# Twenty slots for the final row gathers of a two-layer graph network, in place of a ring of four

## The chip, the cores and the metric

The kernel runs on one core of a Trainium2 chip. The metric is the device time of one execution in microseconds (us), as the median of several runs; less is better. A core has a matrix engine (PE), a vector engine (DVE), a scalar engine (ACT), a general engine (POOL) and a synchronising engine (SP), each with its own instruction stream. They meet only at semaphores. DMA transfers are issued by SP and by POOL and carried out by 16 DMA engines; a transfer adds 16 to its semaphore when all of it has landed.

## The reference

The program computes two layers of a graph network on 1250 nodes of 512 features. Each layer has a neighbourhood average, an attention part and a feed-forward part. The change touches only the end of the last feed-forward part, a mixture of 16 experts of which each token uses two:

```python
dispatch, combine, loss = top2_gating(x, w_gating)
expert_inputs = jnp.einsum('bnd,bnec->ebcd', x, dispatch)
hidden = jax.nn.relu(jnp.einsum('ebcd,edh->ebch', expert_inputs, w1))
expert_outputs = jnp.einsum('ebch,ehd->ebcd', hidden, w2)
output = jnp.einsum('ebcd,bnec->bnd', expert_outputs, combine)
...
x = x + _L1_ffn_ref(_layernorm(x, axis=-1)[None], L1_ffn_w_gating, L1_ffn_w1, L1_ffn_w2)[0]
return x
```

For each of the 1250 tokens the last step takes two rows of expert outputs (512 floats each), weighs each with its gate and adds both to x.

## The kernel before

The 1250 tokens lie as NT = 10 tiles of TP = 125 tokens, a token per partition. The order of the work is written out by hand: there is a block per engine, and the engines wait for each other on named semaphores. The last part runs like this.

POOL scatters the normed tokens (tile XN) to the DRAM table `slots_in`, with 20 indirect DMAs of 125 rows (L641, one for each tile and each of the two choices), issued in a row with no wait between them. The 16 experts then run one after another: SP loads an expert's 312 slots (XE), PE transposes them and multiplies twice, ACT and DVE evacuate the results, and SP stores the expert's outputs (EO) to the DRAM table `slots_out` (L471).

When both semaphores of the output stores (`outs_stored`) are full, POOL gathers the rows back, with 20 indirect DMAs of 125 rows of 2 KB each (L652). Gather n belongs to tile n // 2 and to choice n % 2. It lands in slot n % 4 of the tile GATHER, a ring of four slots with four semaphores `gathered`. So gather n, from n = 4 on, first waits until DVE has used gather n - 4. DVE runs one instruction for each gather (L1838): X = GATHER * gate + X. The first of a tile's two adds raises `half_added`, the second `y_ready`. SP waits for `y_ready` and stores the finished tile of X to the output (L491, ten stores of 250 KB). At the very end SP waits until all ten stores have landed (`stored`, shown by the profile under L123).

The tile XN (20480 bytes in each partition) is last read by the scatters; its neighbour XK in the layout (also 20480 bytes) holds the experts' transposed inputs XET until the last expert's first product.

Of the kernel before, what the change touches and what calls it, by code (L numbers as in the profile page):

```python
# [22 lines left out]
F32, F16, I32 = mybir.dt.float32, mybir.dt.float16, mybir.dt.int32  # L23
ALU, ACT, AX = mybir.AluOpType, mybir.ActivationFunctionType, mybir.AxisListType
ds = bass.ds

N, D, E = 1250, 512, 41250
TP, NT = 125, 10
# [92 lines left out]
def gps_two_layers(nc, t, out):  # L121
    ctx = ExitStack()
    with ctx:  # L123
# [11 lines left out]
        def at(name, shape, dt, where, offset=0):  # L135
            return nc.alloc_sbuf_tensor_at(name, shape, dt, offset=start[where] + offset)
# [4 lines left out]
        X = at("X", [TP, NT, D], F32, "X")  # L141
        XN = at("XN", [TP, NT, D], F32, "XN")
# [3 lines left out]
        AT = at("AT", [TP, 2, NT, N], F16, "AT")  # L146
# [66 lines left out]
        HTMP = at("HTMP", [128, 2, 2 * CAP], F32, "AT")  # L213
        HH = at("HH", [128, 2, 2, 2, CAP], F16, "AT", 4992)
        EO = at("EO", [CT, 2, 3, D], F32, "AT", 9984)
        GATHER = at("GATHER", [TP, 4, D], F32, "AT", 22272)
        ROUTE = at("ROUTE", [TP, 12, NT, NE], F32, "AT", 30464)
        CARRY = at("CARRY", [TP, NT + 1, 2 * NE], F32, "AT", 38144)
        MASK = at("MASK", [TP, NT, 2, NE], F16, "AT", 39584)
# [6 lines left out]
        slots_out = nc.dram_tensor("slots_out", [SLOTS, D], F32).ap()  # L226
# [46 lines left out]
        def sem(name):  # L273
            return ctx.enter_context(nc.semaphore(name))
# [60 lines left out]
        def plan(eng, T):  # L335

            lo = eng.value_load(PLANI[0:1, 0, T:T + 1], min_val=0, max_val=ER)
            n = eng.value_load(PLANI[0:1, 1, T:T + 1], min_val=1, max_val=(ER + SEG) // SEG + 1)
            before = eng.value_load(PLANI[0:1, 2, T:T + 1], min_val=0, max_val=NT * ((ER + SEG) // SEG + 1))
            return lo, n, before  # L340
# [13 lines left out]
            sem(n) for n in ("zero_made", "zero_stored", "scattered", "slots_high", "relu_high", "relu_low"))  # L354
        slots_loaded = [sem(f"slots_loaded{n}") for n in range(2)]
        outs_stored = [sem(f"outs_stored{n}") for n in range(2)]
        gathered = [sem(f"gathered{n}") for n in range(4)]
        half_added, y_ready = sem("half_added"), sem("y_ready")

        prescaled, expert_prescaled = sem("prescaled"), sem("expert_prescaled")  # L360
# [135 lines left out]
        def _(pool):  # L496
            g = nc.gpsimd
# [64 lines left out]
            for T in range(NT):  # L562
                _, n, before = plan(pool, T)
                acc = ACCI[T % 2]
                if T >= 2:
                    bk.filled(pool, "counts_T", 2, T - 2)
                own.step(g.memset(acc[:, :, :], 0))
                with pool.Fori(0, n) as i:
                    pool.wait_ge(lohi_ready, before + i + 4)
                    pool.wait_ge(acc_added, before + i + 2)  # L570
                    g.tensor_tensor(acc[:, :, :], acc[:, :, :], LH[:, :, :], ALU.add).then_inc(acc_added, 1)  # L571
                pool.wait_ge(acc_added, before + n + 2)

                ones = acc[:, :, ONE_COL:ONE_COL + 1]
                own.step(g.tensor_tensor(ones[:, 0, :], ones[:, 0, :], ones[:, 1, :], ALU.add))
                g.tensor_copy(DEG[:, T:T + 1], ones[:, 0, :]).then_inc(deg_ready, 1)
                pool.wait_ge(deg_ready, T + 1)
                g.tensor_copy(ACC[T % 2][:, :, :], acc[:, :, :]).then_inc(counts_float, 1)
# [59 lines left out]
            for c in range(2):  # L638
                pool.wait_ge(places_ready, c + 1)
                for i in range(NT):  # L640
                    g.indirect_dma_start(out=slots_in, out_offset=bass.IndirectOffsetOnAxis(ap=SIDX[:, c, i:i + 1], axis=0),  # L641
                                         in_=XN[:, i, :], in_offset=None).then_inc(scattered, 16)
# [4 lines left out]
            for u in range(2):  # L647
                pool.wait_ge(outs_stored[u], 16 * (NE // 2))
            for n in range(2 * NT):
                if n >= 4:  # L650
                    pool.wait_ge(half_added if n % 2 == 0 else y_ready, (n - 4) // 2 + 1)
                g.indirect_dma_start(out=GATHER[:, n % 4, :], out_offset=None, in_=slots_out,  # L652
                                     in_offset=bass.IndirectOffsetOnAxis(ap=GIDX[:, n % 2, n // 2:n // 2 + 1], axis=0))\
                 .then_inc(gathered[n % 4], 16)


        @block.scalar
# [287 lines left out]
        def _(pe):  # L945
# [122 lines left out]
            for T in range(NT):  # L1068
                _, n, before = plan(pe, T)
                with pe.Fori(0, n) as i:  # L1070
                    pe.wait_ge(seg_int, before + i + 1)
                    for j in range(SEG):
                        if j % SHARE == SHARE - 1:
                            pe.wait_ge(act_onehot_ready, (before + i) * (SEG // SHARE) + (j // SHARE + 2))
                        else:
                            pe.wait_ge(onehot_ready, (before + i) * PER_SEG + (j - j // SHARE + j // BATCH + 2))
                        for h in range(2):
                            last = te.matmul(PS[:, ds((before + i) % 2 * 2 + (4 + h), 1), 0:HW].rearrange("p a c -> p (a c)"),  # L1078
                                             ONEHOT_D[:, j // BATCH, j % BATCH, :], ONEHOT_S[:, j % RING, h * HW:(h + 1) * HW],
                                             start=(j == 0), stop=(j == SEG - 1))  # L1080
                        last.then_inc(onehot_free, 1)
                if T:
                    counts_transposes(T - 1)
# [211 lines left out]
        def _(dve):  # L1295
            v = nc.vector
# [193 lines left out]
            for T in range(NT):  # L1490
                lo, n, before = plan(dve, T)
# [234 lines left out]
            K = [TOK[:, n, :] for n in range(12)]  # L1726
# [105 lines left out]
            for i in range(NT):  # L1832
                for c in range(2):
                    n = 2 * i + c
                    dve.wait_ge(gathered[n % 4], 16 * (n // 4 + 1))
                    if c:
                        dve.wait_ge(half_added, i + 1)
                    v.scalar_tensor_tensor(X[:, i, :], GATHER[:, n % 4, :], K[2 + c][:, i:i + 1], X[:, i, :], ALU.mult, ALU.add)\  # L1838
                     .then_inc(y_ready if c else half_added, 1)


# [28 lines left out]
```

## Time and profile before

| | |
|---|---|
| time, median of 3 runs | 1446.61 us |
| the three runs | 1443.68, 1446.61, 1447.22 us |
| span of the profiled execution, first to last instruction | 1444.7 us |
| busy: PE, DVE, ACT, POOL | 74%, 54%, 33%, 29% of the span |
| last add of DVE starts | 1439.58 us |

The page of the profile gives no other time for the profiled execution than its span. It lies within the three runs' times and 1.9 us below their median. All times below that name a moment are counted in us from the start of that span. The busy shares are averages over the whole program; during the last 50 us only POOL, DVE, SP and the DMA engines do anything.

### The profile page before, as it was taken

To read this page: it belongs to the slowest core of one execution; us is meant where nothing else is said; L and a number is where in the kernel's file an instruction comes from. 1 tells how busy PE (TensorE), PEld (TensorE's weight loads), DVE (VectorE), ACT (ScalarE), POOL (GpSimd) and SP (SyncE) were. 2 spreads that over 40 slices of the span, in tenths; PEclk is the share of its full clock that TensorE was granted. 3 is DMA by queue.
4 is the path that set the end of the run, shared out by engine and by line. 5 is a ranking of instruction groups with operands and counts; after the bars stand their busy time and mean duration, and the time that the engine had idled before them with its cause. 6 is when DMAs were issued, how large, how long until landed. Compare 5 with 4: busy or idle time off the path is not lost.

```text
span 1444.7 us, 18526 instructions
## 1 busy us (share of the span) xinstructions
PE 1071.2 (74%) x5660; PEld 657.1 (45%) x5660; DVE 784.6 (54%) x1284; ACT 471.2 (33%) x717; POOL 417.0 (29%) x249
## 2 busy tenths in 40 slices
PE   1978766666658886599999979999879712887830
PEld 1545633333334453245555645555576511555520
DVE  4395489999983366255541254130545551566633
ACT  1434056666651202154430032123212101444510
POOL 2462044343440000244420064130000243243433
PEclk9998968888778998799999989999989755899975
DMA  4300000000002000821110001010000026677545
GB/s 133 107 30 22 23 0 1 1 0 1 1 1 87 22 0 0 305 66 44 47 56 5 0 1 59 30 59 0 29 1 1 30 74 165 176 216 227 178 113 154
DMA packets 62154, 89.01 MB, mean 62 GB/s; under 512 B 9905, under 2 KB 30005, under 8 KB 61967
## 3 DMA queue, kind: packets, MB, share of 16 engines
q1 hardware_dynamic: 53132, 77.92, 17.3%
q0 software_dynamic: 8960, 10.29, 2.7%
q8 instruction: 36, 0.59, 0.2%
q14 instruction: 26, 0.21, 0.1%
HBM read 56.90 MB, written 31.25 MB: 61 GB/s over the span
## 4 chain that ended last, share of the span: by engine, by line
PE 53%; DVE 16%; issue 13%; ACT 7%; DMA 5%; POOL 3%; DVEq 1%; ACTq 0%; SPq 0%; POOLq 0%
PE PS L954 33%; PE PS L1105 6%; PE PS L1078 5%; DVE ONEHOT_S L1504 3%; DMA GATHER<-slots_out,GIDX 2%; PE PS L1235 2%; PE PS L1128 2%; POOL slots_in L641 2%; DMA STG<-in_L_mix_WkT_dram 2%; DVE XET L1802 1%; ACT AWAY L767 1%; ACT W L900 1%; ACT ONEHOT_S L770 1%; DVE QW L1402 1%; ACT XET L913 1%
## 5 line engine op out<-in xcount | busy, mean ns | idle before, releaser
L1078 PE MATMUL PS<-ONEHOT_S,ONEHOT_D 128*128 128x314 f16 x720 | 150.9, 369 | 87.1 <-DVE ONEHOT_S L1504 70.4
L954 PE MATMUL PS<-XT,GU 128*128 128x416 f16 (+1 forms) x792 | 145.6, 343 | 13.9 <-POOL WD L592 13.9
L1078 PEld LDWEIGHTS PS<-ONEHOT_S,ONEHOT_D 128*128 128x128 f16 x720 | 75.6, 116 | 161.1 <-issue 65.8
L954 PE MATMUL PS<-W,XT 128*125 128x512 f16 x600 | 138.9, 392 | 7.7 <-DVE XN L1568 4.7
L1504 DVE TENSOR_SCALAR ONEHOT_S<-IOTA_S,SRC,SRCV 128x626 f16<-128x626 f16 x280 | 140.4, 561 | 0.2 <-PE PS L1078 0.2
L954 PEld LDWEIGHTS PS<-XT,GU 128*128 128x128 f16 x792 | 77.7, 98 | 86.8 <-issue 28.4
L954 PEld LDWEIGHTS PS<-W,XT 128*125 (+1 forms) x600 | 84.7, 142 | 60.7 <-issue 16.7
L571 POOL TENSOR_TENSOR ACCI<-ACCI,LH 125x1256 int32<-125x1256 int32 x20 | 64.6, 3228 | 135.1 <-DVE LH L1488 135.1
L630 POOL TENSOR_TENSOR W<-STG,W 128x2048 f16<-128x2048 f32 x16 | 65.3, 4083 | 113.9 <-ACT W L900 113.9
L586 POOL TENSOR_TENSOR QUANT<-TERN,QUANT 128x1536 f32<-128x1536 f16 x11 | 34.4, 3125 | 209.3 <-DVE TERN L1557 209.3
L1105 PE MATMUL PS<-AT,XK 125*128 125x416 f16 (+1 forms) x480 | 87.2, 344 | 4.2 <-issue 4.2
L533 POOL TENSOR_TENSOR W<-STG,W 128x2048 f16<-128x2048 f32 x11 | 44.8, 4074 | 144.9 <-ACT W L666 144.9
L954 PE MATMUL PS<-XET,W 128*128 128x312 f16 x384 | 64.1, 333 | 28.9 <-DVE XET L1802 28.9
L767 ACT ACTIVATE AWAY<-IOTA_S,SRCB,SRCV 128x626 f32<-128x626 f16 x80 | 72.7, 909 | 36.7 <-PE PS L1078 32.9
L1807 DVE TENSOR_TENSOR HH<-HTMP,HH 128x624 f16<-128x624 f32 x16 | 43.2, 2702 | 66.3 <-ACT HH L923 66.3
L954 PE MATMUL PS<-XT,W 128*128 128x416 f16 (+1 forms) x432 | 78.1, 339 | 0.0
L954 PE MATMUL PS<-WD,HT 128*125 128x512 f16 x330 | 73.1, 385 | 2.6 <-DVE HT L1604 2.6
L1105 PEld LDWEIGHTS PS<-AT,XK 125*128 x480 | 47.1, 98 | 43.8 <-issue 6.7
L770 ACT ACTIVATE ONEHOT_S<-AWAY,VALUES 128x626 f16<-128x626 f32 x80 | 65.3, 817 | 2.6
L1501 DVE TENSOR_TENSOR ONEHOT_D<-IOTA_D,DREL 128x768 f16<-128x768 f16 x60 | 61.3, 1022 | 8.0 <-DVE DREL L1492 4.4
L954 PEld LDWEIGHTS PS<-XET,W 128*128 128x128 f16 x384 | 40.8, 109 | 53.8 <-issue 35.0
L954 PE MATMUL PS<-W,HH 128*104 128x512 f16 x288 | 64.6, 379 | 0.0
(270 smaller groups left out, 1753.6 us busy)
## 6 DMA issues: line engine op xcount, KB each, us to landing
STG<-in_L_ffn_w_dram SPq DMA_DIRECT2D x32, 512.0 KB, 4.6
slots_in<-ZERO SPq DMA_DIRECT2D x1, 9984.0 KB, 29.8
XE<-slots_in SPq DMA_DIRECT2D x16, 624.0 KB
slots_out<-EO SPq DMA_DIRECT2D x16, 624.0 KB
STG<-in_L_mix_w_qkv_dram SPq DMA_DIRECT2D x3, 1024.0 KB, 5.2
counts_low_kept<-AT SPq DMA_DIRECT2D x1, 3051.8 KB
STG<-in_L_ffn_w_gateT_dram SPq DMA_DIRECT2D x11, 256.0 KB, 3.0
STG<-in_L_ffn_w_upT_dram SPq DMA_DIRECT2D x11, 256.0 KB, 3.4
```

What stands on the lines that cost most here:

```text
L533: g.tensor_tensor(w[:, 1, :], STG[stage_slot(n)][:, :], w[:, 0, :], ALU.subtract)\
L571: g.tensor_tensor(acc[:, :, :], acc[:, :, :], LH[:, :, :], ALU.add).then_inc(acc_added, 1)
L586: g.tensor_tensor(QUANT[:, par, :, :], TERN[:, :, :], QUANT[:, par, :, :], ALU.mult)\
L630: g.tensor_tensor(W[e % 3][:, 1, :], STG[(e + NU + 1) % 2][:, :], W[e % 3][:, 0, :], ALU.subtract)\
L767: s.activation(AWAY[:, :], IOTA_S[:, :], ACT.Abs, bias=SRCB[:, ds(first + j, 1)], scale=SRCV[:, ds(first + j, 1)])\
L770: s.activation(ONEHOT_S[:, j % RING, 0:ONE_COL], AWAY[:, :], ACT.Relu, bias=VALUES[:, j:j + 1], scale=-1.0)\
L954: last = te.matmul(dst, a, b, start=(n == 0), stop=(n == len(pairs) - 1))
L1078: last = te.matmul(PS[:, ds((before + i) % 2 * 2 + (4 + h), 1), 0:HW].rearrange("p a c -> p (a c)"), ONEHOT_D[:, j // BATCH, j % BATCH, :] ...
L1105: ins = te.matmul(B[3 * u + c][:, 0:n], XK[:, pa, sb, ds(i * 256 + 128 * u, 128)], AT[:, pb, sb, lo:lo + n], start=first and sb == 0, stop ...
L1501: v.tensor_tensor(ONEHOT_D[:, j // BATCH, :, :], IOTA_D[:, :].unsqueeze(1).to_broadcast([128, BATCH, 128]), DREL[:, T % 2, ds(first + j, B ...
L1504: v.tensor_scalar(ONEHOT_S[:, j % RING, 0:ONE_COL], IOTA_S[:, :], SRC[:, ds(first + j, 1)], SRCV[:, ds(first + j, 1)], ALU.is_equal, ALU.m ...
L1807: v.tensor_tensor(HH[:, par, 1, :, :].rearrange("p m c -> p (m c)"), HTMP[:, par, :], HH[:, par, 0, :, :].rearrange("p m c -> p (m c)"), A ...
```

## The change

The tile GATHER gets 2 * NT = 20 slots instead of four and moves from the region AT to the region XN, where its 40960 bytes cover XN and XK. There are 20 `gathered` semaphores, one for each gather. POOL's waits for DVE between the gathers are gone. DVE waits for the gather's own semaphore.

```diff
-        GATHER = at("GATHER", [TP, 4, D], F32, "AT", 22272)
+        GATHER = at("GATHER", [TP, 2 * NT, D], F32, "XN")
...
-        gathered = [sem(f"gathered{n}") for n in range(4)]
+        gathered = [sem(f"gathered{n}") for n in range(2 * NT)]
...
             for n in range(2 * NT):
-                if n >= 4:
-                    pool.wait_ge(half_added if n % 2 == 0 else y_ready, (n - 4) // 2 + 1)
-                g.indirect_dma_start(out=GATHER[:, n % 4, :], out_offset=None, in_=slots_out,
+                g.indirect_dma_start(out=GATHER[:, n, :], out_offset=None, in_=slots_out,
                                      in_offset=bass.IndirectOffsetOnAxis(ap=GIDX[:, n % 2, n // 2:n // 2 + 1], axis=0))\
-                 .then_inc(gathered[n % 4], 16)
+                 .then_inc(gathered[n], 16)
...
-                    dve.wait_ge(gathered[n % 4], 16 * (n // 4 + 1))
+                    dve.wait_ge(gathered[n], 16)
                     if c:
                         dve.wait_ge(half_added, i + 1)
-                    v.scalar_tensor_tensor(X[:, i, :], GATHER[:, n % 4, :], K[2 + c][:, i:i + 1], X[:, i, :], ALU.mult, ALU.add)\
+                    v.scalar_tensor_tensor(X[:, i, :], GATHER[:, n, :], K[2 + c][:, i:i + 1], X[:, i, :], ALU.mult, ALU.add)\
```

On POOL, the end of the instruction stream before the change is this (STG and W are the experts' weights; the number at a row's start is its place in the stream):

```order
296 L630 TENSOR_TENSOR W_55<-STG_59,W_55 128x2048 [waits high_split]
297 L652 DMA GATHER<-slots_out,GIDX 125x512 [waits outs_stored1,outs_stored0,gather_rows]
298 L652 DMA GATHER<-slots_out,GIDX 125x512 x3
299 L652 DMA GATHER<-slots_out,GIDX 125x512 [waits half_added]
300 L652 DMA GATHER<-slots_out,GIDX 125x512 [waits y_ready]
```

And this is the same place after it:

```order
296 L630 TENSOR_TENSOR W_55<-STG_59,W_55 128x2048 [waits high_split]
297 L650 DMA GATHER<-slots_out,GIDX 125x512 [waits outs_stored1,outs_stored0,gather_rows]
298 L650 DMA GATHER<-slots_out,GIDX 125x512 x19
299 L123 UNCONDITIONAL_BRANCH
```

The sixteen gathers that waited for DVE one by one, by turns on `half_added` and `y_ready`, now follow the first four without a wait; nothing else on POOL moved.

On DVE, the last adds before the change:

```order
1423 L1838 SCALAR_TENSOR_TENSOR X<-GATHER,TOK,X 125x512 [waits gathered0]
1424 L1838 SCALAR_TENSOR_TENSOR X<-GATHER,TOK,X 125x512 [waits half_added,gathered1]
1425 L1838 SCALAR_TENSOR_TENSOR X<-GATHER,TOK,X 125x512 [waits gathered2]
1426 L1838 SCALAR_TENSOR_TENSOR X<-GATHER,TOK,X 125x512 [waits half_added,gathered3]
```

And after it:

```order
1423 L1836 SCALAR_TENSOR_TENSOR X<-GATHER,TOK,X 125x512 [waits gathered16]
1424 L1836 SCALAR_TENSOR_TENSOR X<-GATHER,TOK,X 125x512 [waits half_added,gathered17]
1425 L1836 SCALAR_TENSOR_TENSOR X<-GATHER,TOK,X 125x512 [waits gathered18]
1426 L1836 SCALAR_TENSOR_TENSOR X<-GATHER,TOK,X 125x512 [waits half_added,gathered19]
```

The adds stand in the same places in the same order; only the semaphore that each waits for has another number. On PE, ACT and SP nothing moved.

## Rows read from the trace of the kernel before

**Rows 1.** The chain that ended last, in order of time, 1380 to 1446: start, us, what

```profile
by line: DMA GATHER<-slots_out,GIDX 54.7%; PE PS L954 10.8%; DMA slots_out<-EO 7.0%; issue 6.4%; DVE X L1838 5.8%; POOL GATHER L652 5.6%; DVE EO L1817 1.1%; POOLq L123 0.4%; POOLq L648 0.1%
...
1403.23 8.01 DMA GATHER<-slots_out,GIDX
1411.27 0.76 DVE X L1838
1412.03 0.28 issue
1412.32 7.58 DMA GATHER<-slots_out,GIDX
```

**Rows 2.** Waits, 1385 to 1446: us in total, times, longest

```profile
DVE X L1838 <- DMA GATHER<-slots_out,GIDX: 37.3, 17, 11.2
...
POOL GATHER L652 <- DVE X L1838: 12.1, 11, 2.1
```

**Rows 3.** Timeline of POOL and DVE: start, us, engine, what, idle before

```profile
1393.30 1.25 POOL L652 DMA_INDIRECT GATHER<-slots_out,GIDX  x1 [19.87 <-DMA slots_out<-EO]
1394.86 1.22 POOL L652 DMA_INDIRECT GATHER<-slots_out,GIDX  x1 [0.31 <-issue]
1396.38 1.21 POOL L652 DMA_INDIRECT GATHER<-slots_out,GIDX  x1 [0.30 <-issue]
...
1412.32 1.65 POOL L652 DMA_INDIRECT GATHER<-slots_out,GIDX  x1 [1.32 <-DVE X L1838]
...
1420.97 1.70 POOL L652 DMA_INDIRECT GATHER<-slots_out,GIDX  x1 [1.29 <-DVE X L1838]
...
1431.85 1.22 POOL L652 DMA_INDIRECT GATHER<-slots_out,GIDX  x1 [1.62 <-DVE X L1838]
...
1439.58 0.75 DVE L1838 SCALAR_TENSOR_TENSOR X<-GATHER,TOK,X 125x512 f32<-125x512 f32 x1 [3.21 <-DMA GATHER<-slots_out,GIDX]
```

**Rows 4.** All instructions on the tile GATHER

```profile
L1838 DVE SCALAR_TENSOR_TENSOR X<-GATHER,TOK,X x20: 750/752/768, 1398.9 to 1439.6; 125x512 f32<-125x512 f32 x20
...
DMA to landing us min/median/max: 5.4/6.7/8.0
```

**Rows 5.** SP: its ten stores, the last alone, and its waits from 1393 on

```profile
1401.22 39.40 SPq L491 DMA_DIRECT2D out_dram<-X  x10
...
1440.36 0.26 SPq L491 DMA_DIRECT2D out_dram<-X  x1
...
SPq L123 <- DMA out_dram<-X: 3.6, 1, 3.6
```

**Rows 6.** The 20 scatters of POOL, issued with no wait between them

```profile
1181.33 1.80 POOL L641 DMA_INDIRECT slots_in<-XN,SIDX  x1 [0.30 <-issue]
1183.43 1.19 POOL L641 DMA_INDIRECT slots_in<-XN,SIDX  x1 [0.30 <-issue]
...
1201.33 1.18 POOL L641 DMA_INDIRECT slots_in<-XN,SIDX  x1 [0.30 <-issue]
...
DMA to landing us min/median/max: 4.9/5.6/6.1
```

**Rows 7.** DMA queues, 1393 to 1445: packets, MB, share of 16 engines

```profile
q0 software_dynamic: 4480, 5.14, 37.6%
q1 hardware_dynamic: 1300, 2.56, 14.1%
```

**Rows 8.** DMA queue while only the last store runs, 1441.2 to 1443.4

```profile
q1 hardware_dynamic: 102, 0.21, 31.9%
```

**Rows 9.** DMA busy tenths in 40 slices, 1393 to 1401.2

```profile
DMA  0000000000190321225653474992435679643645
```

**Rows 10.** Stretches 1393 to 1402 and 1402 to 1436: us, busy by engine, PEclk, DMA share, GB/s

```profile
1393.00:1402.00 9.00, 0.00 (x0) 0.00 (x0) 1.50 (x2) 0.00 (x0) 6.61 (x6) 0.50 0.43 109
1402.00:1436.00 34.00, 0.00 (x0) 0.00 (x0) 12.43 (x17) 0.00 (x0) 18.59 (x15) 0.50 0.62 177
```

## The prediction

> **What bounds the kernel now.** I first read the chain that ended last [rows 1]. Over its last 66 us it is made of gathers in flight (54.7%), and the engines' own work is little: the adds have 5.8%. A piece of it shows the pattern: a gather is issued at 1403.23, its rows are there 8.01 us later, DVE adds for 0.76 us, POOL takes 0.28 us to begin, and the next gather of the same slot starts at 1412.32. So each slot makes a round trip, and with four slots the tail runs at four gathers for each round trip.
>
> The view of the waits shows the same from both ends [rows 2]: DVE waits 37.3 us in 17 pieces for gathers, and POOL 12.1 us in 11 pieces for DVE. DVE is not the limit: 20 adds of 752 ns [rows 4] are 15.0 us. In the timeline [rows 3] the first gather starts at 1393.30 and the twentieth at 1431.85. That is 38.55 us for 19 steps, 2.03 us each. Where nothing is waited for, a step is 1.52 us (1394.86 to 1396.38: 1.21 of work and 0.30 of issue). After the last gather's start come 7.73 us until the last add (1439.58), the add (0.75), the last store's issue at 1440.36 (0.26) and the wait for its landing, 3.6 us [rows 5]. That ends at 1444.2; the span ends 0.5 later, at 1444.7.
>
> **The change part by part.**
>
> *The waits of POOL.* All sixteen go, 11 of them with measured idle time. POOL then issues the twenty gathers in a row, as it issues the twenty scatters. Those show that so many in flight do not hold POOL up: from 1183.43 to 1201.33 there are 12 steps of 1.49 us, and the landing stays at 4.9 to 6.1 us [rows 6]. The last gather starts at 1393.30 + 19 x 1.51 = 1422.0. Two of the twenty gathers took 1.65 and 1.70 us instead of 1.21 [rows 3], and a scatter 1.80; I add 0.9 for two such: 1422.9. That is 8.95 us earlier than 1431.85. It is the whole gain if all that follows takes as long as now.
>
> *The last gather's landing.* It took 7.7 us. Gathers land after 5.4 to 8.0 us [rows 4], with at most four in flight and stores beside them. Landing while POOL keeps its own pace, but with no store beside, is shown by the scatters: at most 6.1. In the changed kernel both are there, at a faster pace; I take the upper end, 8.0 us. So it lands at 1430.9.
>
> *The add, and the issue of the last store.* Unchanged: 0.75 + 0.03 + 0.26 = 1.04 us. DVE, with 0.75 us for each gather, keeps up with 1.51.
>
> *The last store.* Now it runs alone, for 3.6 us. While it does, the DMA engines are busy for 31.9% [rows 8], which is 5.1 of 16: a store of 125 rows uses five engines. This is what the change can run into. The stores' queue had 14.1% of 16 engines for 52 us [rows 7], 117 us; for ten stores that is 11.7 each, or 2.35 us on each of five engines. The gathers' queue had 37.6%, 313 us, 15.6 for each gather. Spread evenly over 16 that is 0.98 us per gather and engine. If the stores always use the same five engines, a tile costs those five 2.35 + 2 x 0.98 = 4.3 us of queue time, and POOL will now supply a tile each 3.0 us, where now it takes 4.1. Stores then pile up before the last one. How many is the unknown of this sum. At best none is ahead: 3.6 us. At worst the queue times add up fully: from the first store (1401.2) [rows 5] to 1430.9 are 29.7 us; the gathers from the fifth on and half of the fourth, 16.5 in all, take 16.2 of it; the 13.5 left serve 5.7 of the nine earlier stores, 3.3 stores are ahead, and the last one takes 3.6 + 7.7 = 11.3. But queue time holds time in which a packet waits for memory, which overlaps when more is queued, and the DMA share now is 0.62 in the thick of it [rows 10]. I take one store ahead: 3.6 + 2.35 = 5.95 us.
>
> The rule behind the five is in the Trainium skill, page "DMA: Bandwidth & Descriptors", section "Why a DMA increments its semaphore by 16 and not by 1": a DMA is split over the largest number of engines up to 16 that divides its outer dimension. For 125 that is 5, and the 31.9% agree. It says further that SP's DMAs take the lowest-numbered engines, and POOL's a group that moves on round-robin. No view here names the engines, so that part is not shown; by it the ten stores do share the same five, and the last store would lie between the two ends above, not at the first.
>
> *The new place of GATHER, sixteen more semaphores.* XN and XK are last used by the scatters and the last expert's product, long before 1393, so no wait is added; no instruction stands before the tail that was not there. I cost both at 0. DVE's reads and the landings go to another address of the same memory; if that cost a tenth of an add it would be 0.08 us at the end.
>
> *Sum.* 1422.9 + 8.0 + 1.04 + 5.95 = 1437.9, and 0.5 to the end: a span of 1438.4 against 1444.7, 6.3 us less. The span lies 1.9 us below the median of the runs; I take the difference off the median: 1446.6 - 6.3 = **1440.3 us**.
>
> **The rivals.** A measurement of this kernel tells a change from none at about 0.3%, 4.3 us; so 1442.3 is the border.
>
> *A, the stores' five engines are the bound already (chance 0.27).* For: their load by queue time is 10 x 2.35 + 20 x 0.98 = 43.1 us, and from the first gather packets, at 1395 [rows 9], to the end of the last store are 49.2 us, so they would be full for 88% of it. What can be won is then the idle time alone. Fully stacked, as above, the last store takes 11.3 us and the span is 1443.8: 0.9 us less. With 1.8 stores ahead it is 4.3 us less. This case holds gains of 0 to 4.3 us, 1442.3 to 1446.6. Against: the first and last stores take 3.6 us alone, and the last does begin with nothing ahead of it today.
>
> *B, the queues never fill (0.15).* The shares of 0.43 to 0.62 [rows 10] speak for it, as do the scatters' steady landings. With landing as in the median, 6.7, and no store ahead, the span is 1422.9 + 6.7 + 1.04 + 3.6 + 0.5 = 1434.7, a gain of 10.0; with 5.4 and no long gathers it is 1432.5, 12.2 less. This case holds gains above 8.6: 1434.4 to 1438.0.
>
> *C, the gathers crowd out the stores (0.05), the case on the slower side.* All twenty gathers are queued by 1423, nothing holds them back any more, and if the shared engines serve the gathers first, the stores wait until the gathers have landed, about 1431. Ten stores of 2.35 us then end at 1431 + 1 + 23.5 + 1.25 = 1456.8 (1.25 is what a lone store takes beyond its queue time), 12 us later than now. Slower by 0.3% begins where 7 or more stores are still to do when the last gather lands. Against: today stores are done beside gathers, 2.56 MB in the same 52 us [rows 7], and each gather is served within 8.0 us of its issue. The skill's same page (section "SWDGE vs HWDGE vs iDMA") has each DMA engine take turns between its queues; by that, a store beside a queue of gathers is slowed but never shut out, and no run here shows it at this depth.
>
> *D, it changes nothing because POOL's gathers are paced by something else.* If a gather with more than four before it in the queue took POOL 2.0 us instead of 1.5, the tail would keep its pace. The scatters speak against it (1.49 us in flight behind nineteen); its chance is within A's.
>
> **How the numbers follow.** The forecast, gains of 4.3 to 8.6 us with one store ahead as its middle, has 0.53; B 0.15, A with D 0.27, C 0.05. Faster by over 0.3%: 0.53 + 0.15 = 0.68. Within 0.3%: 0.27. Slower: 0.05. The range leaves out C, the upper third of A and the lower end of B (gains over 10.6): 1436.0 to 1445.0.
>
> **What the profile of the changed kernel would show.** Right: POOL's twenty gathers at steps of 1.5 us, the last starting at 1422 to 1423; no wait of POOL for DVE; the chain through POOL's issues, then one landing of about 8 us, an add, and a store of about 6 us. Rival A shows as a last wait of SP for its stores of 8 us or more; B as one of 3.6 with landings under 7; C as one of more than 15; D as steps of 2 us on POOL. What would make the forecast wrong above all is the number of stores ahead of the last one; 2.35 us hang on each. All before 1393 should be as now.

## The result and the profile after

| | before | after |
|---|---|---|
| median of six runs each | 1446.1 us | 1437.74 us |
| ratio, with its 95% interval | | 0.994 (0.9925 to 0.9956) |
| span of the profiled execution | 1444.7 us | 1436.8 us |

The kernel became about 8 us faster; the interval allows 6.4 to 10.8. The forecast was 6.3 us less, 1440.3 us, with a range of 1436.0 to 1445.0. The profiled execution of the changed kernel took 1438.62 us, 1.8 more than its span. So what lies around the span is 1.8 us here, and the 1.9 us that the prediction found between the median and the span of before were of that kind.

The chain that ended last has changed its make-up. These are shares of the window from 1380 to 1440 (line numbers after L649 are lower by two than in the kernel before):

```profile
by line: POOL GATHER L650 38.6%; DMA GATHER<-slots_out,GIDX 12.5%; issue 10.9%; PE PS L952 10.8%; DMA slots_out<-EO 7.7%; POOLq L123 2.5%; DVE X L1836 1.2%; DVE EO L1815 1.2%; POOLq L648 0.1%
...
1421.44 1.21 POOL GATHER L650
1422.65 0.30 issue
1422.95 7.51 DMA GATHER<-slots_out,GIDX
1430.48 0.75 DVE X L1836
```

Before, gathers in flight had 54.7% and POOL's issues 5.6% [rows 1]. Now only one gather in flight is on the chain, the last, and all others are covered by POOL's own work. The waits agree:

```profile
DVE X L1836 <- DMA GATHER<-slots_out,GIDX: 28.9, 17, 11.2
POOL GATHER L650 <- DMA slots_out<-EO: 19.9, 1, 19.9
POOL GATHER L650 <- issue: 5.8, 19, 0.3
```

POOL's 12.1 us of waits for DVE [rows 2] are gone; between gathers it has only its 0.30 us of issue, 19 times. POOL's timeline, of which some rows:

```profile
1392.79 1.25 POOL L650 DMA_INDIRECT GATHER<-slots_out,GIDX  x1 [19.87 <-DMA slots_out<-EO]
...
1400.49 1.63 POOL L650 DMA_INDIRECT GATHER<-slots_out,GIDX  x1 [0.30 <-issue]
...
1411.55 1.60 POOL L650 DMA_INDIRECT GATHER<-slots_out,GIDX  x1 [0.30 <-issue]
...
1416.48 1.63 POOL L650 DMA_INDIRECT GATHER<-slots_out,GIDX  x1 [0.30 <-issue]
...
1422.95 1.72 POOL L650 DMA_INDIRECT GATHER<-slots_out,GIDX  x1 [0.30 <-issue]
```

The last gather starts 1422.95 - 1392.79 = 30.2 us after the first; before it was 38.6 [rows 3]. The tile's landings and SP's last waits:

```profile
DMA to landing us min/median/max: 5.5/7.3/9.4
...
SPq L491 <- DVE X L1836: 41.2, 10, 13.5
SPq L123 <- DMA out_dram<-X: 4.9, 1, 4.9
```

Landings have become a little longer (before 5.4/6.7/8.0, [rows 4]), and so has the last store (3.6 before, [rows 5]). In the tail only the last store gave something back, 1.3 us: the last gather's own landing took 7.5 us, and 7.7 before. The DMA engines carry the same bytes in less time, with a share of 0.68 in the thick of it in place of 0.62 [rows 10]:

```profile
1402.00:1431.00 29.00, 0.00 (x0) 0.00 (x0) 13.02 (x18) 0.00 (x0) 18.41 (x15) 0.50 0.68 209
```

From here on I compare the **tail**: from the start of the first gather to the end of the span. Before it was 1444.7 - 1393.30 = 51.4 us, after it is 1436.8 - 1392.79 = 44.0. This difference of 7.4 us is the change's. All that lies before the first gather differs by 0.5 us in the two profiles, and the untouched kernel's own runs range over more than that, from 1443.62 to 1450.79.

### The profile page after: what moved, and what is told of

The parts are those of the page before. It is cut to its first block, busy times and chain, and to the rows that moved or that the text cites. A ratio compares the mean times of both kernels' runs of the same rounds, so it can differ in the third digit from the quotient of the medians.

```text
span 1436.8 us, 18526 instructions
## 1 busy us (share of the span) xinstructions
PE 1068.1 (74%) x5660; PEld 654.6 (46%) x5660; DVE 782.3 (54%) x1284; ACT 470.9 (33%) x717; POOL 417.6 (29%) x249
## 4 chain that ended last, share of the span: by engine, by line
PE 54%; DVE 16%; issue 14%; ACT 6%; POOL 4%; DMA 3%; DVEq 2%; SPq 0%; ACTq 0%; POOLq 0%
PE PS L952 34%; PE PS L1103 6%; PE PS L1076 6%; DVE ONEHOT_S L1502 3%; PE PS L1126 2%; PE PS L1233 2%; POOL slots_in L641 2%; DMA STG<-in_L_mix_WkT_dram 2%; POOL GATHER L650 2%; DVE XET L1800 2%; ACT W L898 1%; DVE QW L1400 1%; DVE DREL L1490 1%; ACT XET L911 1%; DVE EO L1815 1%
```

## The experiments

The ratios are to the kernel before, measured on the same chip in the same session. Each is the ratio on record, which can differ by 0.1% from the quotient of the two medians. Where the ratio is missing the kernel was timed once: e3 with 1438.52 us, e6 with 1452.33, e11 with 1473.48. Step, landing, wait and tail come from one profile of each kernel. "Step" is the time from the first gather's start to the last one's, divided by 19. "Landing" is the view of the tile GATHER: minimum, median and maximum from issue to landing.

| kernel | slots | ratio (95%) | step | landing | SP's last wait | tail |
|---|---|---|---|---|---|---|
| before | 4 | | 2.03 | 5.4/6.7/8.0 | 3.6 | 51.4 |
| after | 20 | 0.994 (0.9925 to 0.9956) | 1.59 | 5.5/7.3/9.4 | 4.9 | 44.0 |
| after once more (e9) | 20 | 0.9959 (0.9947 to 0.9971) | 1.59 | 5.2/7.6/9.6 | 5.0 | 44.3 |
| waits kept (e1) | 4 | 1.0 (0.9982 to 1.0018) | 2.05 | 5.3/6.3/8.5 | 3.6 | 50.4 |
| ring of eight (e2) | 8 | 0.9961 (0.9949 to 0.9973) | 1.62 | 5.4/7.9/11.8 | 4.1 | 46.3 |
| one store only (e3) | 20 | | 1.58 | 5.3/5.6/6.2 | 3.6 | 40.5 |
| stores 112 + 13 (e4) | 20 | 0.9924 (0.9898 to 0.995) | 1.64 | 5.3/6.1/6.8 | 1.5 | 41.1 |
| ring of four, stores 112 + 13 (e5) | 4 | 0.9946 (0.9925 to 0.9967) | 1.72 | 5.1/5.6/6.8 | 1.5 | 41.6 |
| stores last (e6) | 20 | | 1.54 | 5.1/5.3/5.6 | 10.3 | 58.2 |
| e4 and gathers of 128 rows (e7) | 20 | 0.9882 (0.9858 to 0.9906) | 1.38 | 3.3/4.6/5.5 | 1.5 | 34.7 |
| e7 with a ring of four (e10) | 4 | 0.9896 (0.9874 to 0.9919) | 1.50 | 3.4/4.5/5.6 | 1.5 | 37.0 |
| ring of two (e11) | 2 | | 3.49 | 5.1/5.6/6.9 | 3.6 | 77.4 |

**Is it the waits, or the place and the semaphores?**

```diff
             for n in range(2 * NT):
+                if n >= 4:
+                    pool.wait_ge(half_added if n % 2 == 0 else y_ready, (n - 4) // 2 + 1)
-                g.indirect_dma_start(out=GATHER[:, n, :], out_offset=None, in_=slots_out,
+                g.indirect_dma_start(out=GATHER[:, n % 4, :], out_offset=None, in_=slots_out,
```

> Only the place and the semaphores of the change: GATHER lies in the region XN and there are 20 semaphores, but POOL keeps its sixteen waits and uses four slots of the twenty. Theory (the waits are the whole gain, their place and number cost nothing): as the kernel before, within 0.3% of its time; from the first gather's start to the end of the span 51.4 us as there, POOL steps of 2.0 us, about 11 waits of POOL for DVE. Rival (a part of the gain comes from the new place or from one semaphore per gather, since two gathers in flight no longer share one): 2 us or more of the gain of 8.4 us are here already, and the tail is 49 us or shorter.

Measured: a ratio of 1.0, a median of 1444.99 us, and POOL waits for DVE for 10.5 us in 7 pieces. The tail of its profile, 50.4 us, is 1.0 shorter than before and not at the rival's 49. The rival falls: the gain is in the waits, and place and semaphores make no difference beyond the 0.2% (2.6 us) that the interval leaves open.

**How many slots are needed?** The same edit with 8 in place of 4.

> The changed kernel with its waits back, but for a ring of eight slots. Theory (a slot's round trip of about 7.4 us landing, 0.8 add and 0.3 issue is 8.5 us, and POOL's own step is 1.51 us, so six slots are enough and the other fourteen buy nothing): time and tail as with twenty slots, 44 us from the first gather's start to the end, and at most two waits of POOL for DVE, under 1 us together. Rival (the deep queue of gathers itself is worth something): tail 45.5 us or longer, five or more waits of POOL.

Measured: 1439.56 us, ratio 0.9961. POOL waited for DVE once, for 0.3 us. The view of the tile GATHER has, under what its engines sat idle for:

```profile
  DVE X L1838: 0.3, 1
```

The tail was 46.3 us, which by itself speaks for the rival (45.5 or longer), but the waits do not: POOL's last gather starts 30.8 us after its first, as with twenty. What is longer is landings, up to 11.8 us, of gathers which no wait held back. So I ran the changed kernel again beside others, with nothing changed.

> The changed kernel once more, unchanged, to compare with the ring of eight and with the spread stores on one chip. Theory (its landings and last store vary from run to run by the chance of which transfers meet): ratio to the kernel before 0.993 to 0.996, tail 43 to 46 us, last wait of SP 3.6 to 6 us, landings at most 9 to 12 us as with eight slots. Rival (twenty slots are truly better than eight): tail 44.2 us or less and no landing over 9.5 us.

Measured: ratio 0.9959, with landings up to 9.6 us, a last wait of 5.0 and a tail of 44.3. That is within the theory, but only 0.1 us beyond both of the rival's borders, so it does not decide between them. In the ratios eight and twenty slots can't be told apart (0.9961 and 0.9959); in the one profile of each, eight is 2 us longer through its landings, and this stays open. The first measured ratio of the changed kernel, 0.994, was at the favourable end: its interval and that of the repetition overlap between 0.9947 and 0.9956.

**What makes the landings long?** First, all output stores but the last are left out, so that the output holds only the last tile.

```diff
-                sp.dma_start(out[i * TP:(i + 1) * TP, :], X[:, i, :]).then_inc(stored, 16)
-            sp.wait_ge(stored, 16 * NT)
+                if i == NT - 1:
+                    sp.dma_start(out[i * TP:(i + 1) * TP, :], X[:, i, :]).then_inc(stored, 16)
+            sp.wait_ge(stored, 16)
```

> The changed kernel without the first nine output stores; only the last tile of the output is stored. Theory (the stores share their five engines with the gathers, which lengthens landings to 7.3 us in the median and 9.4 at most, and one part of a store is still queued ahead of the last one): landings fall to the scatters' 5 to 6.2 us, the last wait of SP is 3.6 us in place of 4.9, tail 44.0 - 1.3 - about 1.5 = 41.2 us. Rival (landings are long because of many gathers in flight, not because of stores): landings stay at 7 us in the median, tail 42.7 us.

Measured on the tile GATHER:

```profile
DMA to landing us min/median/max: 5.3/5.6/6.2
```

These are the scatters' figures [rows 6] to 0.4 us, with twenty gathers issued one behind the other. With a step of 1.58 us only 5.6 / 1.58 = 3.5 of them are under way at a time; it was too much to say, in the prediction, that the twenty are in flight together. Gathers issued without a wait do not lengthen a landing; stores beside them do. The last store takes 3.6 us, and the tail is 40.5: the stores cost the changed kernel 3.5 us, 1.3 of it in the last wait. This shows in the tail alone: in the one timed execution (1438.52 us) the gathers began 3.5 us later than in the profile of the changed kernel, at 1396.3, so that its total is no shorter.

**Do the stores share five engines?** A store of 125 rows is issued as one of 112 and one of 13.

```diff
-                sp.dma_start(out[i * TP:(i + 1) * TP, :], X[:, i, :]).then_inc(stored, 16)
-            sp.wait_ge(stored, 16 * NT)
+                sp.dma_start(out[i * TP:i * TP + 112, :], X[0:112, i, :]).then_inc(stored, 16)
+                sp.dma_start(out[i * TP + 112:(i + 1) * TP, :], X[112:TP, i, :]).then_inc(stored, 16)
+            sp.wait_ge(stored, 32 * NT)
```

> The changed kernel with each output store issued as two, of 112 and of 13 rows, the same bytes. Theory (a store of 125 rows runs on five DMA engines, one of 112 on sixteen, since 112 is a multiple of 16, and one of 13 on thirteen): while only the last store runs, more than ten engines are busy at first, its wait falls from 4.9 us to 2.0 to 2.5; landings of gathers fall to a median under 6.5 and a maximum under 7.5; tail 44.0 - 2.6 - about 1 = 40 to 41 us, total 3 to 4 us faster than with whole stores. Rival (the five are no property of 125 rows, or the issue of twice as many stores costs what the spread gives): last wait 4 us or more and tail 43.5 us or more.

Measured: a median of 1433.62 us, ratio 0.9924, a last wait of 1.5 us in place of 4.9. Stretches are read like [rows 10]. In the middle of the last store the DMA share is 0.66, more than ten of sixteen engines, where a whole store has 31.9% [rows 8]:

```profile
1432.50:1433.50 1.00, 0.00 (x0) 0.00 (x0) 0.00 (x0) 0.00 (x0) 0.00 (x0) 0.50 0.66 205
```

Landings fall to 5.3/6.1/6.8. The second issue costs SP 0.39 us. The tail of 41.1 us is 2.9 shorter than the changed kernel's, just outside the 40 to 41 expected: the last wait fell further than expected, but POOL's last gather starts 31.2 us after its first in place of 30.2. The rival (4 us or more, 43.5 us or more) falls.

The other side of the same question holds all ten stores until the last tile is ready, and leaves nothing out: `sp.wait_ge(y_ready, NT)` in place of `i + 1`.

> The changed kernel, with every output store held until the last tile is ready (rival C of the prediction made real; nothing is left out). Theory (ten stores share the same five engines, 2.1 to 2.35 us each): SP's last wait is 10 stores behind one another, 21 + 1.3 to 23.5 + 1.3 us, less 9 issues of 0.05, so 22 to 25 us; about 5 of 16 DMA engines busy all that time; landings 5.6 in the median; tail 36.1 + 0.3 + 24 + 0.5 = 61 us. Rival (the five engines change from store to store): last wait under 15 us and ten or more engines busy.

Measured, 1452.33 us in its one timed execution, slower than every run of the kernel before in that session (1442.35 to 1449.06). SP's issues and its last wait:

```profile
1427.77 12.02 SPq L491 DMA_DIRECT2D out_dram<-X  x10
...
SPq L123 <- DMA out_dram<-X: 10.3, 1, 10.3
```

and the stretch in which only stores run:

```profile
1430.00:1449.00 19.00, 0.00 (x0) 0.00 (x0) 0.00 (x0) 0.00 (x0) 0.00 (x0) 0.50 0.33 125
```

I had expected the wait alone to hold 22 to 25 us. It holds 10.3, because SP's issues back up too: the ten take 12.02 us. Together they are the 22.3 us expected. Ten stores queued at once keep 0.33 x 16 = 5.3 engines busy. If each took another five, the share would have been higher, as it is in e4. So they do share the same five, and one costs (22.3 - 1.3) / 10 = 2.1 us of them. The tail is 58.2 us where 61 was expected. The Trainium skill, page "DMA: Bandwidth & Descriptors", section "Why a DMA increments its semaphore by 16 and not by 1", has SP's DMAs on the lowest-numbered engines each time; the 0.33 agree as to the same five, though no view numbers them.

**Is the ring bad, or the landing?** The kernel before, with nothing changed but the stores as 112 and 13 rows.

> The kernel before, with its ring of four, and each output store issued as two, of 112 and 13 rows. Theory (of the 2.0 us per gather in the ring of four a part is the long landing beside stores on five engines; with spread stores the landing is 6.1 us, a slot's round trip 7.2, a quarter of it 1.8 us): last gather starts 34 us after the first, last wait of SP 1.5 us, tail from the first gather to the end 43.5 us against 51.4, total near that of the changed kernel without touching the ring. Rival (the ring's waits and the stores' queue are separate costs): the stores give only what they gave behind twenty slots, 44.0 - 41.1 = 2.9 us, tail 48.5 us.

Measured: a median of 1437.64 us, ratio 0.9946, tail 41.6 us:

```profile
POOL GATHER L653 <- DVE X L1839: 6.7, 10, 1.3
...
DMA to landing us min/median/max: 5.1/5.6/6.8
```

Four slots do with spread stores what twenty do with whole ones, and in the tail 2.4 us more. The rival, that the two costs are separate, falls by 7 us: spread stores give 2.9 us of tail behind twenty slots and 9.8 us behind four. The profile was of the shortest of this kernel's four executions, 1433.15 us; its first gather starts at 1389.8, 3.5 us before that of the kernel before, so what was short in it lies mainly ahead of the tail. The ratios say the same without the tail: the gain of 0.54% is 7.8 us, by the interval at least 4.8, where the rival has 2.9.

**Do the gathers share few engines too?** On top of e4, each gather fetches 128 rows; the three more are row 0 of the table and go unused.

```diff
-        GATHER = at("GATHER", [TP, 2 * NT, D], F32, "XN")
+        GATHER = at("GATHER", [128, 2 * NT, D], F32, "XN")
...
-        GIDX = at("GIDX", [TP, 2, NT], I32, "AT", 40832)
+        GIDX = at("GIDX", [128, 2, NT], I32, "AT", 40832)
...
+            own.mark(v.memset(GIDX[:, :, :], 0))
```

> The changed kernel with stores of 112 and 13 rows, and gathers of 128 rows instead of 125; the three rows more are row 0 of the table and are not used. DVE does one small memset more, in the routing. Theory (a gather of 125 rows moves over five DMA engines, one of 128 over sixteen): landings fall from a median of 6.1 to about 4.3 us, POOL's step stays 1.5 us, tail 41.1 - 1.7 = 39.4 us or less, 1.5 us faster in total. Rival (the landing is descriptor work and memory latency, not transfer on five engines): landings above 5.5, tail 41 us.

Measured: **1428.16 us** against 1444.03, ratio 0.9882, the fastest of all. The median landing falls by 1.5 us, about as expected, and the rival (above 5.5) falls. But POOL's own work fell as well, which was not expected:

```profile
L651 POOL DMA_INDIRECT GATHER<-slots_out,GIDX x20: 942/964/1471, 1391.8 to 1418.0; - x20
```

A gather of 128 rows costs POOL 0.96 us in the median, one of 125 rows 1.24 in e4 and 1.21 in the changed kernel. The queue's packets (packets, MB, share) fell from 4480 to 1600 for the twenty gathers (window 1391 to 1425):

```profile
q0 software_dynamic: 1600, 5.24, 53.4%
```

Since POOL's pace is now the bound, this gives more than the landing: 5.1 us of start, 6.4 us of tail in all against e4.

Whether the shorter landing comes from more engines or from fewer packets, this run does not separate, since one edit changed both. Five engines for a gather of 125 rows fit the half microseconds in which the last gather is alone in flight: the DMA share there is 0.32 in e6 and 0.34 in e3, about five of sixteen. This is the one of e6, where the gather before it had landed by 1425.3:

```profile
1425.50:1426.00 0.50, 0.00 (x0) 0.00 (x0) 0.50 (x1) 0.00 (x0) 0.00 (x0) 0.50 0.32 131
```

No profile has such a stretch for a gather of 128 rows.

**The pace as a formula.** Two more runs ask whether POOL's step is the larger of its own work and a slot's round trip (landing, 0.75 of add, 0.3 of issue) divided by the number of slots. One is e7 with POOL's waits and four slots, the other the changed kernel with two.

> Gathers of 128 rows and stores of 112 and 13 rows, as before, but with a ring of four slots and POOL's waits back. Theory (POOL's pace is the larger of its own step and a quarter of a slot's round trip; the step is 1.38 us on average, the round trip 4.6 landing + 0.75 add + 0.3 issue = 5.65, a quarter 1.41): the last gather starts about 27 us after the first (26.1 with twenty slots), tail at most 1 to 1.5 us longer than the 34.7 with twenty, total within 0.2% of it. Rival (the depth of the queue matters by itself): tail 37.5 us or more.

> The changed kernel with a ring of two slots and POOL's waits back; whole stores, gathers of 125 rows. Theory (with two in flight a landing takes the shortest time seen beside stores, 5.4 to 6 us; round trip 5.7 + 0.75 + 0.3 = 6.75, half of it 3.4): the last gather starts 19 x 3.4 = 64 us after the first, last wait of SP 3.6, tail 64 + 5.7 + 1 + 3.6 + 0.5 = 75 us. Rival (gathers beside stores cost a fixed time however few are in flight, 7 to 8 us): half a round trip 4.3, tail 96 us.

Measured: with two slots 1473.48 us in one timed execution and a step of 3.49 us; the formula gives (5.6 + 1.05) / 2 = 3.33 from the median landing. The tail is 77.4 against 75 expected; POOL waits 41.6 us for DVE. The rival's 96 falls. For the ring of four with 128 rows the tail of 37.0 us lies between the theory's 36.2 and the rival's 37.5; the total (1430.19 us, ratio 0.9896) can't be told from e7's. POOL waits 4.7 us in 6 pieces there. When round trip and step are nearly equal, as here (1.39 and 1.38), both have spread, and a gather that lands late holds up the ring while an early one gains nothing. In these runs the formula came out 4 to 11% too low each time: 1.50 measured for 1.39, 1.72 for 1.66 in e5, 2.03 for (6.7 + 1.05) / 4 = 1.94 before, 2.05 for (6.3 + 1.05) / 4 = 1.84 in e1.

## Why the prediction was right

**POOL's waits and pace.** Right: no wait for DVE is left, and the last gather starts 30.2 us after the first. The prediction had 29.6, with two long gathers added to nineteen steps of 1.51; there were four (1.60 to 1.72 us), three of them within the nineteen steps. The saving at this place was 8.4 us instead of 8.95. The reason given, that twenty in flight do not hold POOL up, claimed more than the scatters show: by e3 about 3.5 are under way at a time.

The prediction took the long gathers as they came. The traces show what they go with, an add of DVE that has just started. This is the last one of the changed kernel:

```profile
1422.83 0.75 DVE L1836 SCALAR_TENSOR_TENSOR X<-GATHER,TOK,X 125x512 f32<-125x512 f32 x1 [0.36 <-DMA GATHER<-slots_out,GIDX]
1422.95 1.72 POOL L650 DMA_INDIRECT GATHER<-slots_out,GIDX  x1 [0.30 <-issue]
```

The add started 0.12 us before the gather, and the gather took 0.51 us longer than the usual 1.21. In the twelve profiles 63 of the 240 gathers have an add that started 0.1 to 0.6 us before them. Each is longer than usual by 0.63 us less that lead, to within 0.1 us, as if it could not get on until the add was nearly over. None of the other 177 is more than 0.06 us longer, also where an add starts while they run. In e5 no gather has an add in that place, and none is long; in e4 nine have, and together they cost 2.3 us, which is why the pace of e4 is slower. So the stretch depends on how adds and gathers happen to lie to each other. That the add is the cause is argued from this pattern; no run moved the adds alone.

**The last landing.** Predicted 8.0 from the upper end of [rows 4], measured 7.5, of which 0.5 is the stretch beside an add. The reason given, stores beside gathers at a faster pace, is the one that e3 shows. But the 8.0 was no upper end: landings reached 9.4 us, 9.6 in the repetition.

**The add and the issue.** 1.04 us predicted; 1430.48 to 1431.26 + 0.26 is 1.04.

**The last store.** Predicted 3.6 plus a whole store ahead, 5.95; measured 4.9 and, in the repetition, 5.0. This term was mis-sized most, by 1 us, and it is the one that had been left between two far ends. By 2.1 us for a whole store (e6), the 1.3 us beyond a lone one are about six tenths of a store ahead. That the term came within 1 us is partly luck, since the working left 3.6 to 11.3 open and one store ahead was a choice. The upper end (11.3) had taken queue times as if none overlapped; e6 gives 2.1 us for a store where 2.35 was taken. The mechanism, the same five engines for every store, follows from the DMA shares of e4 and e6.

**Place and semaphores.** Costed at 0, and e1 shows 0 within 0.2%.

**Sum.** Terms after the first gather's start: predicted 29.6 + 8.0 + 1.04 + 5.95 + 0.5 = 45.1, measured 44.0; the start came 0.6 later and the other two terms 0.5 and 1.05 earlier, so the errors cancel in part. The rest of the difference between 1440.3 and 1437.74 is the spread of all that lies before; the repetition gave 1439.37 and a ratio of 0.9959, against 0.9956 forecast.

**The rivals.** A, five engines that are the bound already, did not come: they got the same bytes done in 7.4 us less, and its sign, a last wait of 8 us or more, was 4.9. But it named the cause of what stayed: stores on few engines make the landings long, and e5 shows that the ring of four was slow mainly for this (step 1.72 in place of 2.03). B would have been a last wait of 3.6 and landings under 7 in the median; neither came, in the first profile or in the repetition. By the time alone B could not be told apart: its stretch was 1434.4 to 1438.0, and the median is 1437.74. C did not come, as the stores are not crowded out, and its price was too high: it had a span 12 us longer than before, and e6, in which the stores do wait for the last landing, has a tail 6.8 us longer (58.2 against 51.4). The gathers landed earlier than C had them, and ten stores took 22.3 us where it had 24.75. D falls with POOL's steps.

## What to carry to other kernels

A ring's pace is the round trip of a slot divided by the number of slots, until the issuing engine's own step is the larger: divide the two before adding slots, and expect a step some per cent longer (4 to 11% here). Here that asks for five or six ((7.3 + 1.05) / 1.59 = 5.3); eight were measured, and the other twelve bought nothing that the times show. And read why the round trip is long first: stores of 125 rows kept about five of the sixteen engines busy, and with stores of 112 + 13 rows the ring of four lost most of its cost without being touched. The best version had twenty slots, split stores and gathers of 128 rows.

## What the runs showed of the hardware that was not expected

Three rows more made a gather cheaper for the engine that issues it: 1.21 to 1.24 us in the median for 125 rows, 0.96 for 128, with 4480 packets for twenty against 1600. A gather that POOL begins 0.1 to 0.6 us after an add of DVE has begun takes it up to 0.5 us longer; one that begins before the add does not. SP's issue of a store, 0.26 us when the queue is empty, backs up when ten are queued: 12.02 us from the start of the first to the end of the tenth. And a gather of 125 rows, among twenty issued without a wait and with no stores beside, lands in 5.1 to 6.2 us (e3 and e6), within 0.2 us of the scatters' range.
